# LN and feed-forward of a macaron block: feed-forward products on raw rows in two short-float parts

**Trace summary.** One profiled execution on the slowest core, in us unless ns is written; L12 is line 12 of the kernel. 1 busy time (PEld: TensorE's weight loads), 2 busy tenths in 40 slices (PEclk: granted clock), 3 DMA queues, 4 the chain that ended last, 5 costly groups with the idle time before them and its releaser, 6 DMA issues.

```text
span 188.0 us, 2955 instructions
## 1 busy us (share of the span) xinstructions
PE 179.8 (96%) x765; PEld 118.8 (63%) x765; DVE 169.0 (90%) x399; ACT 133.6 (71%) x324; POOL 106.7 (57%) x125
## 2 busy tenths in 40 slices
PE   7889999999999999999999999999999998999892
PEld 2448867438746677567766577747555754786791
DVE  2997659889998999999899999889999999999982
ACT  5014497576966879898988877999779778499220
POOL 2541253957589565674779265938791672765021
PEclk9999999999999999999999999999999999999999
DMA  5998420330032400011001100110021001102023
GB/s 165 351 413 355 152 77 0 112 112 2 0 115 57 139 31 0 0 56 58 3 0 56 57 0 3 56 58 0 0 74 41 0 2 56 56 2 95 20 101 122
DMA packets 5487, 14.07 MB, mean 75 GB/s; under 512 B 736, under 2 KB 736, under 8 KB 5472
## 3 DMA queue, kind: packets, MB, share of 16 engines
q1 hardware_dynamic: 5472, 13.90, 20.7%
HBM read 9.70 MB, written 4.19 MB: 74 GB/s over the span
## 4 chain that ended last, share of the span: by engine, by line
PE 58%; DVE 22%; POOL 6%; issue 6%; ACT 3%; DMA 3%; SPq 1%; DVEq 1%; POOLq 0%; ACTq 0%
PE bank L1371 26%; PE bank L1349 12%; PE bank L1311 7%; PE bank L1333 6%; PE bank L1282 4%; DVE X L900 3%; DMA XT<-x_turned 3%; DVE SV L946 3%; DVE bn L820 2%; POOL WV L366 2%; DVE WV L955 2%; PE bank L1323 2%; DVE SK L941 2%; DVE KV L934 2%; DVE X L904 1%
## 5 line engine op out<-in xcount | busy, mean ns | idle before, releaser
L352 POOL TENSOR_TENSOR WK<-FK,SK 128x512 f32<-128x512 f32 x16 | 22.8, 1431 | 30.7 <-issue 14.4
L484 ACT ACTIVATE Z<-X,shift,rstd 128x256 f32<-128x256 f32 x56 | 29.6, 592 | 7.4 <-POOL shift L320 7.4
L1349 PE MATMUL bank<-w_o,WV 128*128 128x256 f32 x128 | 30.0, 382 | 1.3 <-DVE WV L989 0.6
L1311 PE MATMUL bank<-centred,XT 128*128 128x256 f32 x128 | 29.7, 380 | 0.4 <-DMA XT<-x_turned 0.4
L1349 PEld LDWEIGHTS bank<-w_o,WV 128*128 128x128 f32 x128 | 23.7, 190 | 8.7 <-issue 5.1
L474 ACT ACTIVATE squares<-X,minus_mean 128x256 f32<-128x256 f32 x56 | 27.8, 499 | 0.2
L1311 PEld LDWEIGHTS bank<-centred,XT 128*128 128x128 f32 x128 | 23.8, 190 | 5.5 <-issue 2.4
L1371 PE MATMUL bank<-XM,w_k 128*128 128x512 f32 x56 | 26.2, 596 | 0.0
L1371 PE MATMUL bank<-XM,w_v 128*128 128x512 f32 x56 | 26.2, 592 | 0.0
L1371 PE MATMUL bank<-XM,w_r 128*128 128x512 f32 x56 | 26.0, 592 | 0.0
L360 POOL TENSOR_TENSOR SS<-WK,Y 128x512 f32<-128x512 f32 x16 | 21.3, 1340 | 4.9 <-ACT Y L549 4.9
(11 more groups left out here) (98 smaller groups left out, 328.7 us busy)
## 6 DMA issues: line engine op xcount, KB each, us to landing
X<-x SPq DMA_DIRECT2D x8, 512.0 KB, 5.3
XT<-x_turned SPq DMA_DIRECT2D x8, 512.0 KB, 4.4
out<-X SPq DMA_DIRECT2D x16, 256.0 KB, 2.1
w_f<-ffn_t SPq DMA_DIRECT2D x1, 256.0 KB, 2.7
w_k<-wk_t SPq DMA_DIRECT2D x1, 256.0 KB, 5.6
w_v<-wv_t SPq DMA_DIRECT2D x1, 256.0 KB, 6.6
w_r<-wr_t SPq DMA_DIRECT2D x1, 256.0 KB, 6.8
w_o<-wo_t SPq DMA_DIRECT2D x1, 256.0 KB, 6.9
```

The source lines that it names most:

```text
L352: nc.gpsimd.tensor_tensor(WK[:, p, m], FK[:, p, m], SK[:, p, m, 0:T], ALU.add).then_inc(wk_ready[m], 1)
L484: nc.scalar.activation((Z2 if n == 2 else Z3)[:, j], XS[n - 1][:, b % depth[n - 1], j], ACT.Identity, bias=shift[n][:, p, j:j + 1], scale= ...
L1311: last = nc.tensor.matmul(token_bank(1, b, h)[:, (j % 2) * C:(j % 2 + 1) * C], XT[:, b % NT, m, j * P:(j + 1) * P], centred[:, m], start=m ...
L1349: last = nc.tensor.matmul(token_bank(2, b, h)[:, (j % 2) * C:(j % 2 + 1) * C], WV[:, b % 2, m, j * P:(j + 1) * P], w_o[:, m], start=m == 0 ...
```

**Timings so far.**

- time, median of 3 runs: 190.24 us (189.97 to 190.56)
- profiled execution: 190.1 us, span 188.0 us
- TensorE (PE): 179.8 us busy, 96% of the span
- VectorE (DVE): 169.0 us busy, 90%
- ScalarE (ACT): 133.6 us busy, 71%
- GpSimd (POOL): 106.7 us busy, 57%
- granted TensorE clock: 1.0 of full speed (2.4 GHz) in all slices

**Task.**

```python
w_ternary = clip(round(weight / scale), -1, 1)       # scale = max(mean(abs(weight)), 1e-5)
ffn(z)    = z @ (w_ternary * scale).T
x = x + 0.5 * ffn(layernorm(x))                       # LN1
x = x + attn(layernorm(x))                            # LN2; projections k, v, r, a scan along the rows, and Wo
x = x + 0.5 * ffn(layernorm(x))                       # LN3
```

**Modification.** The LN1 products of sequences 1 to 7 and the LN3 products of sequences 0 to 6 both run on raw transposed rows split into a high part rounded to `float32r` and the rest, also `float32r`, times `centred_short`, `centred` rounded to the same type. For LN1 the high part is written by ScalarE (`high_x`) and the rest by GpSimd (`low_x`); for LN3 the turned bank is split by ScalarE and VectorE as before, but `X2` itself is turned and `Z3` is gone. The LN3 residual now multiplies by the rows' inverse standard deviation, tile by tile (two operations for a half, not one). The variance's scale and offset and the shift of LN2 move from GpSimd to VectorE. LN1's sums of sequences 2, 4 and 6 move from VectorE's `bn_stats` to ScalarE. The transposed loads have two buffers, not three, and the order of the work on all engines and the use of the banks are set anew.

```diff
-WARM_TURN, WARM_LAST_TURN = 9, 9
+WARM_TURN, WARM_HALF, WARM_OUTPUT = 12, 5, 7
...
+    f12 = mybir.dt.float32r
...
-    NX, NT, N1, N2 = 4, 3, 4, 2
+    NX, NT, N1, N2 = 4, 2, 4, 2
...
+        SQUARED = (None, (2, 4, 6), tuple(range(1, SEQS)), tuple(range(LAST)))
...
             def inverse_std(n, b):
                 p = b % 2
...
-                    pool.wait_ge(square_sum_ready[n], TT * (b + 1 - not_squared[n]))
-                    nc.gpsimd.tensor_scalar(var_eps[n][:, p], square_sum[n][:, p], 1.0 / C, LN_EPS, ALU.mult,
-                                            ALU.add).then_inc(var_ready[n], 1)
...
+                pool.wait_ge(var_ready[n], b + 1)
...
                 nc.gpsimd.tensor_tensor(rstd[n][:, p], var_eps[n][:, p], half_power[:, :],
                                         ALU.pow).then_inc(rstd_ready[n], 1)
-                if n > 1:
-                    pool.wait_ge(rstd_ready[n], b + 1)
-                    nc.gpsimd.tensor_tensor(shift[n][:, p], minus_mean[n][:, p], rstd[n][:, p],
-                                            ALU.mult).then_inc(shift_ready[n], 1)
...
+            def low_x(b, m):
+                pool.wait_ge(x_high_ready[m], b)
+                nc.gpsimd.tensor_tensor(XT_low[:, b % 2, m], XT[:, b % NT, m], XT_high[:, b % 2, m],
+                                        ALU.subtract).then_inc(x_low_ready[m], 1)
...
+            def high_x(b, m):
+                act.wait_ge(xt_loaded[b % NT], 16 * (b // NT + 1))
+                if b >= 3:
+                    for h in range(2):
+                        act.wait_ge(product_ready[1][h], b - 1)
+                nc.scalar.activation(XT_high[:, b % 2, m], XT[:, b % NT, m], ACT.Copy).then_inc(x_high_ready[m], 1)
...
+            def sum_rows(b, h):
...
+                for j in (2 * h, 2 * h + 1):
+                    nc.scalar.activation(squares[1][:, j], X0[:, b % NX, j], ACT.Copy,
+                                         accum_out=row_sum[1][:, p, j:j + 1]).then_inc(x_sum_ready, 1)
...
+            def variance(n, b):
...
+                if n == 2:
+                    nc.vector.tensor_scalar(var_eps[2][:, p], square_sum[2][:, p], 1.0 / C, LN_EPS, ALU.mult,
+                                            ALU.add).then_inc(var_ready[2], 1)
+                else:
+                    dve.wait_ge(inverse_scale_ready, 3)
+                    nc.vector.tensor_scalar(var_eps[n][:, p], square_sum[n][:, p], inverse_scale_c[:, :],
+                                            eps_scaled[:, :], ALU.mult, ALU.add).then_inc(var_ready[n], 1)
+
+            def shift_rows(b):
+                p = b % 2
+                dve.wait_ge(rstd_ready[2], b + 1)
+                nc.vector.tensor_tensor(shift[:, p], minus_mean[2][:, p], rstd[2][:, p],
+                                        ALU.mult).then_inc(shift_ready, 1)
...
             def residual(n, b, h):
...
+                if n == 3:
...
                     for j in (2 * h, 2 * h + 1):
                         nc.vector.scalar_tensor_tensor(X3[:, p, j], bank[:, j % 2], rstd[3][:, p, j:j + 1],
                                                        X2[:, b % N2, j], ALU.mult, ALU.add).then_inc(x_ready[3][h], 1)
                     return
-                if n == 3:
-                    nc.vector.scalar_tensor_tensor(X3[:, p, half], bank, half_scale[:, :], X2[:, b % N2, half],
-                                                   ALU.mult, ALU.add).then_inc(x_ready[3][h], 1)
                     return
...
-                nc.vector.tensor_tensor(z_low[:, m], turned[m][:, :], z_high[:, m], ALU.subtract).then_inc(low_ready[m], 1)
+                nc.vector.tensor_tensor(X2T_low[:, m], turned[m][:, :], X2T_high[:, m],
+                                        ALU.subtract).then_inc(low_ready[m], 1)
...
             def ffn_first(b, h):
                 token_bank_free(1, b, h)
...
+                for m in range(CH):
+                    pe.wait_ge(x_low_ready[m], b)
                 for j in (2 * h, 2 * h + 1):
...
+                    parts = [(part, m) for m in range(CH) for part in (XT_high, XT_low)]
+                    for i, (part, m) in enumerate(parts):
                         last = nc.tensor.matmul(token_bank(1, b, h)[:, (j % 2) * C:(j % 2 + 1) * C],
-                                                XT[:, b % NT, m, j * P:(j + 1) * P], centred[:, m],
-                                                start=m == 0, stop=m == CH - 1)
+                                                part[:, b % 2, m, j * P:(j + 1) * P], centred_short[:, m],
+                                                start=i == 0, stop=i == len(parts) - 1)
                 last.then_inc(product_ready[1][h], 1)
...
-                    parts = [(part, m) for m in range(CH) for part in (z_high, z_low)]
+                    parts = [(part, m) for m in range(CH) for part in (X2T_high, X2T_low)]
                     for i, (part, m) in enumerate(parts):
                         last = nc.tensor.matmul(token_bank(3, b, h)[:, (j % 2) * C:(j % 2 + 1) * C],
-                                                part[:, m, j * P:(j + 1) * P], ternary[:, m],
+                                                part[:, m, j * P:(j + 1) * P], centred_short[:, m],
                                                 start=i == 0, stop=i == len(parts) - 1)
```

More of the change, by code:

```diff
@@ L88, in macaron @@
         XT = sb("XT", [P, NT, CH, T])
+        XT_high = sb("XT_high", [P, 2, CH, T], f12)
+        XT_low = sb("XT_low", [P, 2, CH, T], f12)
         X1 = sb("X1", [P, N1, TT, C])
@@ L103, in macaron @@
         rstd = [None] + [sb(f"rstd{n}", [P, 2, TT]) for n in (1, 2, 3)]
[L104 to L109, removed]
+        row_sum = [None] + [sb(f"row_sum{n}", [P, 2, TT]) for n in (1, 2, 3)]
+        minus_mean = [None] + [sb(f"minus_mean{n}", [P, 2, TT]) for n in (1, 2, 3)]
+        square_sum = [None] + [sb(f"square_sum{n}", [P, 2, TT]) for n in (1, 2, 3)]
+        shift = sb("shift", [P, 2, TT])
+        X2T_high = sb("X2T_high", [P, CH, T], f12)
+        X2T_low = sb("X2T_low", [P, CH, T], f12)
         XM = sb("XM", [P, 2, CH, T])
         EK = sb("EK", [P, 2, CH, T])
+        X2T = EK[:, (LAST - 1) % 2]
         KV = sb("KV", [P, 2, CH, T])
@@ L162, in columns, with squared_before @@
             return slice(h * T // 2, (h + 1) * T // 2)
-        not_squared = [None, None, 1, 0]
+        SQUARED = (None, (2, 4, 6), tuple(range(1, SEQS)), tuple(range(LAST)))
+        def squared_before(n, b):
+            return sum(seq < b for seq in SQUARED[n])
         def pair(name):
@@ L185, in macaron @@
         rstd_ready = [None] + [sem(f"rstd_ready{n}") for n in (1, 2, 3)]
[L186 to L189, removed]
+        minus_mean_ready = [None] + [sem(f"minus_mean_ready{n}") for n in (1, 2, 3)]
+        square_sum_ready = [None] + [sem(f"square_sum_ready{n}") for n in (1, 2, 3)]
+        x_sum_ready, shift_ready = sem("x_sum_ready"), sem("shift_ready")
+        z_ready = pair("z_ready")
+        centred_short_ready = sem("centred_short_ready")
+        x_high_ready, x_low_ready = pair("x_high_ready"), pair("x_low_ready")
         first_shift_ready = sem("first_shift_ready")
@@ L372, in _ @@
             half_inverse_std(2, 0, 1)
+            low_x(1, 1)
+            low_x(1, 0)
             inverse_std(1, 1)
+            low_x(2, 1)
+            low_x(2, 0)
+            inverse_std(2, 1)
+            low_x(3, 0)
+            denominator(0, 1)
             denominator(0, 0)
-            inverse_std(2, 1)
-            denominator(0, 1)
             times_guess(0, 0)
             times_guess(0, 1)
+            numerator_times_guess(0, 0)
             inverse_std(1, 2)
-            numerator_times_guess(0, 0)
+            low_x(3, 1)
@@ L393, in _ @@
+            low_x(4, 1)
+            inverse_std(1, 4)
+            numerator_times_guess(1, 1)
+            inverse_std(1, 5)
+            numerator_times_guess(1, 0)
+            low_x(5, 0)
             denominator(2, 1)
             denominator(2, 0)
+            low_x(5, 1)
+            inverse_std(3, 0)
+            low_x(6, 0)
+            times_guess(2, 1)
             times_guess(2, 0)
-            inverse_std(1, 5)
-            inverse_std(3, 1)
-            times_guess(2, 1)
-            numerator_times_guess(2, 0)
@@ new lines, in _ @@
+            low_x(7, 0)
+            low_x(6, 1)
+            numerator_times_guess(2, 0)
+            denominator(3, 0)
+            inverse_std(1, 6)
+            times_guess(3, 0)
+            denominator(3, 1)
+            inverse_std(3, 1)
+            inverse_std(2, 5)
+            low_x(7, 1)
+            numerator_times_guess(3, 0)
+            times_guess(3, 1)
+            numerator_times_guess(3, 1)
+            inverse_std(1, 7)
+            denominator(4, 1)
+            denominator(4, 0)
@@ L588, in _ @@
             exp_k(0, 1)
+            clamp_k(0, 0)
+            high_x(3, 0)
+            exp_k(0, 0)
             first_k(0, 1)
-            normalize(2, 1, 1)
```

(274 more changed lines are left out.)

690 lines of the change are left out of this document (296 added, 394 removed), and 30 rows, old and new, of tables (PRODUCTS, PROJECTIONS).

**Forecast.** The prediction took TensorE as the middle's limit before the change and VectorE after it. From 190.24 us it took off 5.5 us of VectorE idle time and added 1.4 us of VectorE work: 186.1 us, between 182.0 and 190.3 us.

**Effect.** Change in run time: +4.7%.

The changed kernel takes 199.19 us (median; 198.82 to 201.81) against 190.12 us before: 1.047 times as long, 95% interval 1.044 to 1.049. The longest of its four runs had a lower granted clock than the others (0.978 against 0.991 to 0.996) and is left out of the ratio. Its profiled span is 197.0 us, 9.0 us more than before.

The account below looks back on a forecast made before the run.

Parts of the forecast that it names:

- A half of the LN1 product falls from 1.73 to 0.87 us, as f16 does: TensorE, LN1 products: float32r taken to run as f16 does; 14 halves give back 14 x 0.86 = 12.0 us.
- The feared case: TensorE: float32r takes twice f16's time, LN1 wins nothing, LN3 costs 12.2 us more, about 202 us; chance of slower 0.13.
- VectorE becomes the limit: Middle of the kernel: TensorE's 12.0 us saving is more than VectorE can follow, so VectorE limits instead.
- VectorE's work grows by 1.4 us: VectorE: statistics 6.8 us off, LN3 residual pairs 2.8 us on, 34 small operations 5.4 us on.
- Two thirds of 8.4 us of idle time come back: VectorE, 20 to 158 us: of 8.4 us idle, 5.5 us won, helped by shorter GpSimd paths and no Z3.
- GpSimd has room for the split: 64 to 158 us: ScalarE and GpSimd, with 14.3 and 33.4 us idle, should find room for the splits.

**Why the prediction was wrong.**

The main cause: VectorE and GpSimd block each other when both work on operands in SBUF (the on-chip memory that they share), and the change has them meet far more often. VectorE's instructions were longer than the shortest of their kind by 15.7 us in sum (called the excess here), against 4.9 us before, and these 10.8 us are most of the 12.8 us by which VectorE's busy time grew. 26 of its instructions were held, 11 before, and each ended a fixed time, by its kind, behind the end of a GpSimd operation on 128x512 (1.08 us for the scans). With GpSimd's long operations replaced by constant fills of about the same length, which read nothing, the changed kernel fell from 199.2 to 188.5 us and the kernel before from 190.7 to 188.2 us: the contention costs 10.7 us in the one and 2.5 us in the other, and without it the two differ by 0.3 us, which is within the noise.

The Trainium skill (SBUF — State Buffer, Who interferes with whom) says that a VectorE instruction with two SBUF inputs contends with a GpSimd instruction that reads SBUF but not with one that only writes it, and that the one that comes second is blocked until the other's instruction is over. By that rule the traces agree for GpSimd's operations on 128x512: the shift of 4 numbers a row took between 145 and 1229 ns and ended 0.02 us behind GpSimd's sum, and with fills the scan's longest fell from 2222 to 1239 ns. They differ for GpSimd's power on 4 numbers a row, which reads SBUF too: five VectorE operations with two SBUF inputs started while one was running, and none was held (the three scans took 1212 to 1214 ns). The same section says that `tensor_scalar` can enter a two-port mode that contends with GpSimd's writes as well. By that rule the rest is of the right kind: with fills 3.1 us of excess remained in the changed kernel, 1.8 us of it on the variances, which are `tensor_scalar` and ended 0.02 to 0.03 us behind a fill, and none of it on the scans. No run here shows the mode that they ran in.

Point by point:

- "A half of the LN1 product falls from 1.73 to 0.87 us, as f16 does": nearly right. A half in float32r took 0.94 us for both LN1 and LN3, so by these rows TensorE's gain was 14 x 0.79 - 14 x 0.07 = 10.1 us and not 12.0 us. Its busy time fell by 4.3 us only (179.8 to 175.5 us), and with LN1 alone put back in f32 it rose by 8.9 us; six more warm-up products in the change (10.7 us against 9.3 us) are a part of the difference, the rest is not accounted for. The feared case, float32r at twice the time of f16, did not come; its 202 us are near the measured time for another reason.
- "VectorE becomes the limit": right, though a part of its busy time is waiting for GpSimd. It had 1.2 us of idle time from 64 to 158 us, and TensorE had gaps of 6.2 us there.
- "VectorE's work grows by 1.4 us" (fewer statistics, two LN3 residual operations in place of one, 34 small operations for variances and shifts, each at a mean from the kernel before): this is the step that failed. It grew by 12.8 us. The sum took the means as if they belonged to the operations and put the waiting for GpSimd at nothing, and that waiting grew by 10.8 us. By groups, whose durations overlap and add up to more than the busy time: the statistics gave back 5.4 us (6.8 forecast) and the LN3 residual cost 1.6 us (2.8 forecast). The small operations cost 14.7 us (5.4 forecast), of which 7.0 us was excess. The `SV` scan and the numerator, which the change does not touch and the sum left out, cost 4.4 us more. Without contention the 1.4 us would have come close: with fills VectorE is busy for 167.8 us in the changed kernel and 165.7 us in the one before, 2.1 us more. That is partly luck, since the small operations still lasted 11.4 us there, in part under their neighbours.
- "Two thirds of 8.4 us of idle time come back": wrong too. In the two middle stretches VectorE's idle time fell from 8.44 to 5.58 us, by 2.9 us and not by 5.5 us, and a part of what filled it was waiting for GpSimd. Over the whole span it was the same with fills in both, 19.5 and 19.7 us. A TensorE with 5.2 us less to do (173.2 against 178.4 us) did not shorten the kernel even there; what holds VectorE's idle time up was not tested.
- "GpSimd has room for the split": its 33.4 us of idle time from 64 to 158 us were true, but its work is not free for VectorE. Cutting its subtraction to 8 of 512 columns for sequences 3 to 7 gave 5.0 us, with no change to VectorE's own work.

Two stories that looked as good did not hold alone. Variances and shifts put back on GpSimd gave 0.9 us only: VectorE's 7.2 us came back as 6.3 us of idle time, GpSimd had 16.0 us more to do, and the excess moved to other operations (12.7 us). With GpSimd's subtraction cut short alone 10.7 us of excess were left; only with both edits together did it come down to 7.0 us and the time to 192.8 us. The new order of the work is not needed for the loss either: the products alone in the order of the kernel before took 200.3 us, with 12.9 us of excess; a part of that time, by an estimate at most 4.9 us, may come from a granted clock of 0.83 to 0.84 in three stretches of 10 us, behind gaps of TensorE. And TensorE's shorter LN1 product is worth having: with LN1 back in f32 and its split gone, the rest of the change took 201.4 us, 2.2 us more than with it. But the change as a whole won nothing where the contention was taken away (188.5 against 188.2 us).

**What to carry to other kernels.**

Before you move work to an "idle" GpSimd, count the VectorE operations that it can hold: here those with two operands in SBUF and `tensor_scalar` on SBUF. Each can be held for the rest of a long GpSimd operation that runs, and the profile books that as busy. Compare the shortest with the mean of a group; a group whose mean is well above its shortest while its work is fixed (here 145 and 525 ns for the shift) is waiting, and where it ends tells for whom. None of the VectorE groups that read an operand from PSUM (the memory that TensorE writes) grew here. So where VectorE and GpSimd are both needed, a split that goes through ScalarE, or keeps one operand in PSUM, is worth a try; for LN1 neither was tried here.

**What was not expected of the hardware.**

- A VectorE operation on 4 numbers a row, 0.145 us by itself, took up to 1.229 us next to a GpSimd operation on 128x512, and the profile shows neither a wait nor a releaser for it.
- Taking 28 such operations away did not take the excess away (15.7 to 12.7 us): the next operations on SBUF met GpSimd instead.
- A matmul of a 128x128 by a 128x256 float32r tile takes 0.118 us in a row of them (1.88 us for 16) against 0.109 us in f16 (0.87 us for 8), though its weight load is shown at 188 ns against 98 ns.
